# Packed tap matmuls, convolution blocks in the small tasks' banks, and a softplus minimum on VectorE in the first quarter

### What does this kernel compute?

```python
def _conv_seq(x, ...):
    x = relu(bn(conv3x3(relu(bn(conv3x3(x, sign(w1)))), sign(w2))) + x)        # layer 0, batch statistics
    xn = layernorm(x over channels)                                             # layer 1, in 4 chunks of 16 channels
    xi, z = split(xn_chunk @ in_proj_w.T)                                       # 32 inner channels
    u = silu(causal depthwise conv(xi, 4 taps) + conv_b)
    dt, Bm, Cm = split(u @ x_proj_w.T)
    delta = softplus(dt @ dt_proj_w.T + dt_proj_b)
    h_l = h_(l-1) * exp(delta_l * A) + (delta_l * u_l) * Bm_l                   # scan over 3136 pixels, 16 states
    y_l = sum_n h_l[n] * Cm_l[n] + u_l * D
    x = xn + (y * silu(z)) @ out_proj_w.T
    x = sum_g W3[g] @ (conv3x3(W1[g] @ x + b1[g], W2[g]) + b2[g]) + b3 + x      # layer 2, 32 groups
    for k in (k_td, k_dt, k_lr, k_rl):                                          # layer 3, four directions
        row_i = x_i + relu(conv_1x9(row_(i-1), k))
```

### Which lines change?

The pixels of a tile are copied by two DMA transfers into `xpack`, whose lower 64 partitions hold them and whose upper 64 hold them shifted by one pixel. Two matmuls over 128 rows take the place of four over 64 filled rows, and the gate matmul reads `xpack` too. Each block moves to slot 13, into the bank that is next among the small tasks; VectorE takes it out after slot 15. For the tiles of the first quarter, GpSimd's subtraction, ScalarE's Relu and GpSimd's second subtraction, which make min(a, b) as a - relu(a - b), become one minimum on VectorE in slot 14. The zeroing of `x3`'s edge rows moves from the start of the first stage to the end of the second, and work for tiles past the last one is left out.

```diff
-PE_AT = {0: ["tap0"], 1: ["last3", "tap1"], 2: ["tap2", "tap3"], 3: ["z"], 4: ["project"], 5: ["lnc"], 6: ["bc0"],
-         7: ["dt"], 8: ["sum0", "bc1"], 9: ["lnv"], 11: ["sum1"], 14: ["sum2"]}
+PE_AT = {0: ["tap0"], 1: ["last3"], 2: ["tap1"], 3: ["z"], 4: ["project"], 5: ["lnc"], 6: ["bc0"],
+         7: ["dt"], 8: ["sum0", "bc1"], 9: ["lnv"], 11: ["sum1"], 13: ["blk"], 14: ["sum2"]}
-DVE_AT = {3: ["gate"]}
+DVE_AT = {3: ["gate"], 14: ["min"]}
-SP_AT = {2: ["copy"], 8: ["part0"], 11: ["part1"], 13: ["part2"], 14: ["store"]}
+SP_AT = {2: ["copy"], 8: ["part0"], 11: ["part1"], 10: ["pack"], 13: ["part2"], 14: ["store"]}
...
+                soon, late = (3 if p else 4), ST - 4
+                self.has_ln = t < soon or t >= late and p + 1 < PAIRS
...
         def conv_tap(pe, st, k):
...
-                pe.wait_ge(S["xn_ready"], st.far_xn)
-            a = st.far_k * T + k
-            mm = pe.matmul(ps[:, TMP_BANK + bank, 0:T], wtap[:, st.far_s, k, :], xn[:, a:a + T],
-                           start=(k == 0), stop=(k == 3))
+                pe.wait_ge(packed[st.far % 2], st.far // 2 * 32 + 32)
+            mm = pe.matmul(ps[:, TMP_BANK + bank, 0:T], wtap[:, k, :], xpack[:, st.far % 2, 2 * k:2 * k + T],
+                           start=(k == 0), stop=(k == 1))
...
+        def pack_pixels(sp, tile):
+            if tile >= 2:
+                sp.wait_ge(S["tmp_done"], Z_DONE[tile - 2])
+            s, k = tile % ST // KT, tile % KT
+            sp.wait_ge(S["xn_ready"], tile // ST * KT + k + 1)
+            for shift in range(2):
+                sp.dma_start(xpack[C * shift:C * shift + C, tile % 2, :],
+                             xn[C * s:C * s + C, k * T + shift:k * T + shift + T + 2]).then_inc(packed[tile % 2], 16)
...
+        def light(st):
+            return not st.ahead and st.far < SPAN
...
+        def delta_min(v, st):
+            v.wait_ge(S["d_s1"], st.far + 1)
+            v.tensor_tensor(dexp[:, :], dexp[:, :], dln[:, :], ALU.min).then_inc(S["d_min"], 1)
...
         def delta_log(g, st):
...
             g.tensor_tensor(dln[:, :], dln[:, :], dq[:, :], ALU.add).then_inc(S["d_s1"], 1)
+            if light(st):
+                return
             g.wait_ge(S["d_s1"], st.far + 1)
             g.tensor_tensor(dq[:, :], dexp[:, :], dln[:, :], ALU.subtract).then_inc(S["d_gap"], 1)
...
         def delta_times_u(g, st):
...
-            g.wait_ge(S["d_clip"], st.far + 1)
-            g.tensor_tensor(dexp[:, :], dexp[:, :], dq[:, :], ALU.subtract).then_inc(S["d_min"], 1)
+            if not light(st):
+                g.wait_ge(S["d_clip"], gaps_by(st))
+                g.tensor_tensor(dexp[:, :], dexp[:, :], dq[:, :], ALU.subtract).then_inc(S["d_min"], 1)
...
-        def conv_step(pe, G, m, alone=False):
+        def conv_step(pe, G, m):
...
-            if not alone and PREVIOUS[("step", G, m)][0] == "block":
-                bank_free(pe, ("step", G, m))
...
+                            elif name == "blk":
+                                if st.tile in BLOCK_AT:
+                                    wait_bank(pe, st, name)
+                                    conv_block(pe, *BLOCK_AT[st.tile], TMP_BANK + BANK_NO[(st.tile, name)] % 2)
...
+                        if j == 5 and st.tile in BLOCK_AT:
+                            load_block(sp, *BLOCK_AT[st.tile])
+                        if j == 5 and st.tile - 1 in BLOCK_AT:
+                            keep_block(sp, *BLOCK_AT[st.tile - 1])
...
+                        if j == 15 and st.tile in BLOCK_AT:
+                            block_out(v, *BLOCK_AT[st.tile], TMP_BANK + BANK_NO[(st.tile, "blk")] % 2)
```

More of the change, by code:

```diff
@@ L37 @@
 EPS = 1e-5
-PE_AT = {0: ["tap0"], 1: ["last3", "tap1"], 2: ["tap2", "tap3"], 3: ["z"], 4: ["project"], 5: ["lnc"], 6: ["bc0"],
-         7: ["dt"], 8: ["sum0", "bc1"], 9: ["lnv"], 11: ["sum1"], 14: ["sum2"]}
+PE_AT = {0: ["tap0"], 1: ["last3"], 2: ["tap1"], 3: ["z"], 4: ["project"], 5: ["lnc"], 6: ["bc0"],
+         7: ["dt"], 8: ["sum0", "bc1"], 9: ["lnv"], 11: ["sum1"], 13: ["blk"], 14: ["sum2"]}
 PE_US = {"tap": 0.9, "las": 0.95, "pro": 1.1, "z": 0.9, "lnc": 0.95, "lnv": 0.95, "bc0": 0.9, "bc1": 0.9, "dt": 0.9,
-         "sum": 0.95, "spread": 0.2, "skip": 0.9, "block": 2.25, "step": 1.9}
+         "sum": 0.95, "blk": 2.25, "spread": 0.2, "skip": 0.9, "block": 2.25, "step": 1.9}
 ACT_AT = {0: ["prescale"], 4: ["relu", "cast0"], 5: ["silu", "u", "z", "exp"], 6: ["evacuate"], 7: ["lnc", "cast1"], 8: ["bc0"],
           9: ["dt"], 10: ["dt2", "bc1"], 11: ["lnv"], 15: ["shift", "clip"]}
-DVE_AT = {3: ["gate"]}
+DVE_AT = {3: ["gate"], 14: ["min"]}
 POOL_AT = {1: ["add_x"], 4: ["rest0"], 7: ["rest1"], 10: ["delta_log"], 12: ["scale"], 15: ["delta_u"]}
-SP_AT = {2: ["copy"], 8: ["part0"], 11: ["part1"], 13: ["part2"], 14: ["store"]}
+SP_AT = {2: ["copy"], 8: ["part0"], 11: ["part1"], 10: ["pack"], 13: ["part2"], 14: ["store"]}
 LEAD = {"du": 3, "decay": 4, "drive": 1, "load": 11}
@@ L52 @@
 TASKS = [{"tap0": "u"}.get(n, n) for j in range(16) for n in PE_AT.get(j, ())
-         if n[:2] in ("bc", "ln", "z", "dt") or n == "tap0"]
+         if n[:2] in ("bc", "ln", "z", "dt", "bl") or n == "tap0"]
 PACK_A = [("conv1", 6 * P), ("conv2", 6 * P), ("halves", P), ("vecs", 5)]
-PACK_C = [("gate_in", 2 * P), ("spread_bc", 2 * P), ("reduce_n", 4 * DI), ("skip", P), ("proj_out", C),
+PACK_C = [("gate_in", P), ("spread_bc", 2 * P), ("reduce_n", 4 * DI), ("skip", P), ("proj_out", C),
           ("residual", 2 * C), ("centre", P), ("average", P), ("vecs", 6)]
-PACK_P = [("conv_in", 2 * P), ("taps", 4 * P), ("select_d", 4 * P), ("dt_rows", 2 * P), ("a_log", 16)]
+PACK_P = [("conv_in", P), ("taps", 2 * P), ("select_d", 4 * P), ("dt_rows", 2 * P), ("a_log", 16)]
 PACK_D = [("w1b1", C + 1), ("w2", 9 * P), ("w3", C), ("ident", C), ("b3", C), ("ones", 1), ("b2", 1)]
@@ L140, in build @@
             wc = sb(m, "wc", [P, ncc])
-            wtap = sb(m, "wtap", [P, 2, 4, P])
+            wtap = sb(m, "wtap", [P, 2, P])
+            xpack = sb(m, "xpack", [P, 2, T + 2])
             wdt = sb(m, "wdt", [P, P])
@@ L205, in build @@
         xin_loaded = [sem(f"d_xin_loaded{i}") for i in range(XIN)]
+        packed = [sem(f"c_packed{i}") for i in range(2)]
         staged_out = [sem(f"d_staged_out{i}") for i in range(2)]
@@ L338, in build @@
                  ("lnc", 2), ("lnv", 2), ("u", 1), ("z", 1), ("dt", 1)]
[L339 to L347, removed]
         DU_BANK, SCNN_BANK, TMP_BANK, Y_BANK, O_BANK = 0, 4, 5, 7, 7
@@ L359, in __init__, with stands @@
                 self.far = p * ST + (t + 2)
[L360 to L365, removed]
+                self.far_u = UB[ft]
+                soon, late = (3 if p else 4), ST - 4
+                self.has_ln = t < soon or t >= late and p + 1 < PAIRS
+                self.ln_pair = p if t < soon else (p + 1) % PAIRS
+                self.ln_k = t + KT - soon if t < soon else t - late
+                self.ln = self.ln_pair * KT + self.ln_k
                 self.ln_out = self.tile
             def tmp(self, name):
-                i = AT[(self.t, name)]
-                return self.p * TMP + (i + BASE), (i + BASE) % 2
+                return TASK_DONE[(self.tile, name)], BANK_NO[(self.tile, name)] % 2
             def two_back(self, name):
[L374 to L377, removed]
+                return TASK_LIST[BANK_NO[(self.tile, name)] - 2]
+        FAR = ("tap0", "tap1", "u", "z", "dt", "dt2", "delta_log", "clip", "delta_u")
+        NEXT = ("bc0", "bc1", "cast0", "cast1", "rest0", "rest1", "copy", "part0", "part1", "part2")
+        def stands(st, name):
+            if name in FAR:
+                return st.far < TILES
+            if name in NEXT:
+                return st.next < TILES
+            return st.has_ln or name not in ("lnc", "lnv", "prescale", "relu", "shift", "add_x", "scale")
         class Ahead:
@@ L392, in two_back, with tile_of @@
                 i = AHEAD.index((name, self.k)) - 2
-                return AHEAD[i] if i >= 0 else None
+                return TASK_LIST[i] if i >= 0 else None
+        def tile_of(g, b):
+            k, i = b // IMG, b % IMG
+            return (g * GP + i // 2) * ST + i % 2 * KT + min(k + 1, KT - 1)
+        BLOCKS_LEFT = sorted(((g, b) for g in range(GROUPS) for b in range(BLOCKS)), key=lambda e: (tile_of(*e), e[1]))
+        BLOCK_NO = {e: n for n, e in enumerate(BLOCKS_LEFT)}
+        BLOCK_AT = {}
+        TASK_LIST = [(n, k) for n, k in AHEAD]
+        TASK_DONE, BANK_NO, Z_DONE, done = {}, {}, {k: AHEAD.index(("z", k)) + 1 for k in range(2)}, len(AHEAD)
+        for tile in range(TILES):
+            st = Step(tile // ST, tile % ST)
+            for name in TASKS:
+                if name == "blk":
+                    if not BLOCKS_LEFT or tile < tile_of(*BLOCKS_LEFT[0]) + 2:
+                        continue
+                    BLOCK_AT[tile] = BLOCKS_LEFT.pop(0)
+                    TASK_LIST.append((name, BLOCK_NO[BLOCK_AT[tile]]))
```

(120 more changed lines are left out.)

46 lines of the change are left out of this document (19 added, 27 removed).

### What does the profiler show before the change?

The page is one execution under the profiler, slowest core; times in us unless marked ns, Lnnn a source line. Parts: engine busy times, 40 slices in busy tenths (PEclk is TensorE's granted clock), DMA queues, the critical chain, the costliest instruction groups (busy, mean ns, idle before and its releaser), DMA issues. The chain is left out here.

```text
span 8081.5 us, 108343 instructions
## 1 busy us (share of the span) xinstructions
PE 6926.8 (86%) x31741; PEld 4163.9 (52%) x31741; DVE 6670.6 (83%) x9221; ACT 5321.7 (66%) x9423; POOL 5911.0 (73%) x5627
## 2 busy tenths in 40 slices
PE   8896877878888999999789999999789999996876
PEld 8893333333334555555435555555255555554665
DVE  6776989898989898999889999999898989894111
ACT  0135777777776778777777787777677787773221
POOL 0005989898988888888888888888888888884000
PEclk9998989898989999999989999999899999998999
DMA  9774666565667565656776566656865656565001
GB/s 169 166 179 123 179 166 180 166 178 163 181 173 191 162 164 159 164 165 162 184 194 169 159 166 163 165 157 164 208 172 162 167 159 166 161 164 137 2 2 32
DMA packets 1187366, 1261.38 MB, mean 156 GB/s; under 512 B 475904, under 2 KB 1172992, under 8 KB 1186816
## 3 DMA queue, kind: packets, MB, share of 16 engines
q1 hardware_dynamic: 950784, 1177.89, 54.9%
q10 hardware_dynamic: 236032, 77.08, 4.2%
HBM read 995.47 MB, written 181.59 MB: 146 GB/s over the span
## 5 line engine op out<-in xcount | busy, mean ns | idle before, releaser
L651 POOL TENSOR_TENSOR hs<-hs,bsp 128x448 f32<-128x448 f32 x3584 | 3718.2, 1059 | 411.5 <-DVE hs L641 401.2
L641 DVE TENSOR_TENSOR_SCAN hs<-da,hs,ps 128x448 f32<-128x448 f32 x3072 | 3491.6, 1137 | 0.0
L631 DVE TENSOR_TENSOR ps<-ps,bsp 128x448 f32<-128x448 f32 x3585 | 2200.3, 614 | 368.6 <-PE ps L615 367.9
L621 ACT ACTIVATE da<-da,nega 128x448 f32<-128x448 f32 x3588 | 2252.7, 661 | 51.5 <-issue 37.4
L856 PE MATMUL ps<-pv,ws 128*128 128x224 f32 x8800 | 1882.2, 359 | 218.1 <-DVE pv L920 122.4
L856 PEld LDWEIGHTS ps<-pv,ws 128*128 128x128 f32 x8800 | 1642.4, 190 | 502.3 <-DVE pv L920 202.7
L615 PE MATMUL ps<-stack,seld 96*128 96x448 bf16 x3587 | 1277.6, 370 | 349.4 <-DVE hs L641 260.9
L615 PEld LDWEIGHTS ps<-stack,seld 96*128 96x128 bf16 x3587 | 344.3, 98 | 1328.0 <-DVE hs L641 801.6
L920 DVE SCALAR_TENSOR_TENSOR pv<-ps,R 128x224 f32<-128x224 f32 x880 | 412.5, 469 | 734.6 <-PE ps L856 734.4
L662 PE MATMUL ps<-hs,wc 128*32 128x448 f32 x7200 | 964.2, 589 | 1.5 <-POOL hs L651 1.2
L422 PE MATMUL ps<-xn,wtap 128*128 128x448 f32 x1808 | 857.6, 577 | 9.7 <-ACT xn L526 9.7
(11 more groups left out here) (123 smaller groups left out, 8066.8 us busy)
## 6 DMA issues: line engine op xcount, KB each, us to landing
da<-delta_copy SPq DMA_DIRECT2D x3595, 224.0 KB, 3.8
stack<-parts SPq DMA_DIRECT2D x2700, 28.0 KB, 2.6
delta_copy<-dlt SPq DMA_DIRECT2D x225, 224.0 KB, 1.9
xin<-x_column_pairs SPq DMA_DIRECT2D x224, 145.0 KB, 3.5
x_column_pairs<-otile SPq DMA_DIRECT2D x225, 116.0 KB, 3.1
lnx<-in_x SPq DMA_DIRECT2D x115, 224.0 KB, 2.6
lny<-y_nchw SPq DMA_DIRECT2D x115, 224.0 KB, 2.8
xpad<-in_x SPq DMA_DIRECT2D x64, 392.0 KB, 7.1
```

What stands on the lines that cost most here:

```text
L621: a.activation(da[:, j % SLOTS, :], da[:, j % SLOTS, :], ACT.Exp, scale=nega[:, j:j + 1])\
L631: v.tensor_tensor(du, du, bsp[:, st.t % 2, 0, :], ALU.mult).then_inc(S["dbu_done"], 1)
L641: v.tensor_tensor_scan(hs[:, j, 1:T + 1], da[:, j % SLOTS, :], ps[:, DU_BANK + j % 4, 0:T], 0.0 if first else hs[:, j, T:T + 1], ALU.mult, ...
L651: g.tensor_tensor(hs[:, j, 0:T], hs[:, j, 1:T + 1], bsp[:, st.t % 2, 1, :], ALU.mult)\
```

### How long did it take before?

| | before |
|---|---|
| time, median of 3 runs | 8072.02 us (8068.12 to 8075.87) |
| profiled execution: time, span | 8083.31 us, 8081.5 us |
| granted TensorE clock, mean | 0.943 |
| busy: TensorE, VectorE, GpSimd, ScalarE | 6926.8, 6670.6, 5911.0, 5321.7 us |
| gate operations (one a tile, 225 in all), first and last start | 713.4 and 7371.2 us |
| gate operations from 1400 to 2200 us, and from 4000 to 6000 us | 28, and 66 |

### What was predicted before the run?

The prediction took VectorE to set the main loop's pace, idled by TensorE's queue. Gains of 150 us (later quarters), 40 us (first quarter) and 10 us (ends) sum to 200 us off 8072, near 7872 us, range 7760 to 7985.

### What happened to the run time?

The edit hardly moved the run time (-0.27%).

The changed kernel takes 8053.27 us (median of 7 runs, 8037.97 to 8060.53) against 8071.94 us before: a ratio of 0.9973, 95% interval 0.9963 to 0.9982. It is faster by 0.27%, some 20 us, where 200 us were forecast.

The account below looks back on a forecast made before the run.

Parts of the forecast that it names:

- The later quarters: Last three quarters: with two tap matmuls fewer on TensorE, 168 tiles gain 0.9 us each, 150 us.
- VectorE's 2.9 us of waiting a tile: From 4000 to 6000 us, VectorE's waits for state spread, row steps and blocks, all issued by TensorE; a third expected back.
- The sentence that GpSimd's unchanged work limits the gain: Last three quarters: GpSimd keeps all its work, so the gain ends near the first quarter's 28.6 us a tile.
- The copies, held to be off the path: The pixels' two extra copies a tile start a tile ahead, off the path; no cost was put on them.
- The first quarter: GpSimd loses two operations of 1.14 us a tile, VectorE gains one of 0.6 us; net 0.7 us in 56 tiles, 40 us.
- The ends: Dropped work at the ends of the stages gives perhaps 10 us.
- The way to a slower end: Less-loaded TensorE gets a lower clock, VectorE waits in slot 14: about 8155 us; chance 0.08 of slower by over 0.2%.
- The feared wait of VectorE in slot 14: In slot 14 VectorE waits each tile for GpSimd's lagging sum; 1.5 us more in 56 tiles, within the slower case.

### Why was the prediction wrong?

The forecast was 7872 us and the kernel took 8053, because the time was charged to the wrong thing. **What paces this kernel are waits in the engines' in-order queues, along a chain from GpSimd over ScalarE and SyncE's transfers to TensorE, and not the number of TensorE's matmuls.** With the two tap matmuls a tile put back alone, the kernel took 8050.91 us, a ratio to before of 0.9971 (0.9958 to 0.9983), against 0.9973 (0.9963 to 0.9982) with them removed. With less work for GpSimd and ScalarE in the later quarters' tiles, and TensorE's instructions as they were, it took 7936.89 us, 116 us less. With nothing changed but the order in ScalarE's queue, u and z ahead of the Relu and the first cast, it took 8125.79 us: the later tiles that normalize new pixels fell from 31.26 to 29.61 us, and the others rose from 28.54 to 29.92 us.

**The later quarters, 150 us forecast.** The step that failed is the one that gave back a third of VectorE's 2.9 us of waiting a tile because TensorE sheds 1.1 us. The traces give 31 us over these three quarters (5049.9 us of tiles before, 5018.8 after), and the taps none of them. That VectorE was released by a matmul was read rightly; what held that matmul was not asked. Nor did the taps spare too little: the forecast took one record of 626 ns for a tap matmul, but the trace holds two records of each, and two matmuls fewer spared 1.8 us a tile in the later quarters (484.4 to 242.0 us from 3000 to 7000 us, 132 tiles). In that stretch the kernel without the two matmuls had 233 us less of tap matmuls than with them put back. About 125 us of it went into the other matmuls, which ran at a lower granted clock (0.94 against 0.97), and 108 us into TensorE's waits. In the tiles that normalize new pixels, TensorE stands at a layer-norm matmul for a bank that ScalarE's u must empty, and ScalarE stands for GpSimd. In one such tile TensorE stood 3.95 us and then ran at 1.2 GHz, so that nine matmuls of a row step took 3.57 us where ten had taken 2.19, and VectorE waited 5.62 us. Taking GpSimd's two subtractions and ScalarE's Relu out of the later quarters' tiles too, with TensorE's instructions untouched, took such tiles from 31.26 to 29.88 us and TensorE's wait at that place from 207.6 to 86.8 us. The sentence that GpSimd's unchanged work limits the gain was in the forecast, but only as a floor far below the tile time. What the 31 us come from, the blocks' new banks or something else, stays open.

**The copies, held to be off the path.** This step failed outright. The forecast had them a tile ahead. They are, except at the start. From 3000 to 7000 us no stand of SyncE at such a copy was longer than 0.6 us (22 us in 49 stands). But in the first four tiles the copy stands in SyncE's queue from slot 10 for pixels that are ready in slot 15, and the state stack's transfers wait behind it: SyncE stood 59 us there in four stands. These tiles took 39.9 us instead of 29.8, 40 us in all. With those four copies moved to the end of the tile in SyncE's queue the tiles took 28.9 us and the kernel 8014.23 us.

**The first quarter, 40 us forecast.** That GpSimd's two operations weigh more than VectorE's one was right: with the minimum back on GpSimd and ScalarE the kernel was 52 us slower, 8109.35 us. It is the one part of the change that a run shows to pay, and without it the kernel is slower than before (ratio 1.0038, 1.0023 to 1.0052). But the quarter as a whole lost 29 us (1579.4 to 1608.8 us): 40 us at the copies, and only 11 us gained in the other 52 tiles, 0.2 us a tile instead of the forecast 0.7. The sum left out a price of the rest of the change. Without the minimum those 52 tiles took about 31 us more than in the kernel before; those that do not normalize took 27.40 us against 25.80, and VectorE waited 1.3 us a tile in them for the block, a wait that they did not have before. That points to the blocks' new place, which no run tried alone. With the minimum this wait is 0.2 us, but the minimum itself takes 0.79 us of VectorE in these tiles (0.94 us on average, where the gate's 0.6 was put), and they took 26.77 us.

**The ends, 10 us forecast.** The first gate came 17 us earlier in the profiled run, and 9 to 13 us earlier in those of the five variants of it.

**The way to a slower end.** A lower clock was feared and came: 0.96 to 0.93 from 5000 to 6000 us. It had the effect that was feared, though not the price: the remaining matmuls took back about half of what the taps saved, 125 of 233 us between 3000 and 7000 us, and the kernel with more matmuls at the higher clock took as long. The feared wait of VectorE in slot 14 also came, but only in four tiles, and for SyncE's queue, not GpSimd's sum.

### What carries over to other kernels?

When a busy engine releases the bound one, ask what that engine itself last waited for before charging the wait to its load: TensorE was 88% busy from 5000 to 6000 us, and still the time was the same with two matmuls fewer in every tile, because the other matmuls ran at a lower clock for about half of what was saved and TensorE waited for the rest. Split a loop's tiles by kind before averaging, since here the longest waits sat in the half that normalizes. And a transfer that is ready early in the steady state can stand at the head of its queue in the first rounds, so follow a new wait in an in-order queue through the first tiles, with all that is issued behind it.

### What did the runs show of the hardware?

VectorE's minimum reads two operands from SBUF and took 598 to 1517 ns (median 789) in the changed kernel's 54 uses; the gate, of the same size with one operand in PSUM, took 585 to 633 ns in 225. The Trainium skill, page "SBUF — State Buffer", section "Who interferes with whom", says that a VectorE instruction with two SBUF inputs contends with a GpSimd instruction that reads SBUF, and one with at most one such input, outside the two-port modes, does not. The trace agrees, and shows how much it costs. Of the 54 minima, 52 began while a GpSimd instruction was running, and each ended 477 to 485 ns after that instruction did. The other two began with no more than 48 ns of one left, and took 598 and 601 ns. GpSimd pays as well: the multiplication that it started during a minimum took 1.36 us (median), against a mean of 1.06 us for all of them.

TensorE's granted clock fell after it had stood in a queue. In one tile of the changed kernel it was 1.00 (2.4 GHz) before TensorE stood for 3.95 us at 4741 us, 0.51 (1.2 GHz) in the 5.3 us behind that, and then 1.00 again. So a wait cost more than its own length: the row step behind it ran at little over half its speed, nine matmuls in 3.57 us where ten had taken 2.19 us just before.
